# Graph attention on one core: the mask matmuls in four column groups, next to the weighted sums

## The edit

Each mask matmul with a stationary of 128 keys becomes four matmuls with 32 keys each, at the four column positions of the array, as the weighted sums have them. The moving operand and the output are the same in total. In the turn, all row scores now come before the masks, and the two masks and the two halves of the weighted sums alternate: mask, half, mask, half.

```diff
+            def in_groups(out, stationary, moving, start):
+                for lo in range(0, 128, VW):
+                    last = pe.matmul(out[lo:lo + VW], stationary[:, lo:lo + VW], moving, start=start, stop=True,
+                                     tile_position=(0, lo), skip_group_check=True)
+                return last
...
                 for r in range(BLOCKS):
-                    last = pe.matmul(tile_ps[half][:, r // 2, r % 2 * HALF:(r % 2 + 1) * HALF],
+                    last = in_groups(tile_ps[half][:, r // 2, r % 2 * HALF:(r % 2 + 1) * HALF],
                                      pen[:, pen_slot(chunk, r), t * ROWS:t * ROWS + WIDE],
                                      diag[:, chunk % 2, r, 2 * half:2 * half + 2, :].rearrange("p e n -> p (e n)"),
-                                     start=False, stop=True, skip_group_check=True)
+                                     False)
                 last.then_inc(tile_masked, 1)
...
                     for row in rows[0:2] if not shared else []:
                         row_score(*row)
                     tile_score(chunk, t, 1)
+                    for row in rows[2:] if not shared else rows:
+                        row_score(*row)
+                    tile_mask(chunk, t, 0)
                     if before[0] >= 0:
                         weigh(*before, 0)
-                    tile_mask(chunk, t, 0)
-                    for row in rows[2:] if not shared else rows:
-                        row_score(*row)
                     tile_mask(chunk, t, 1)
                     if before[0] >= 0:
                         weigh(*before, 1)
```

## The program it belongs to

```python
feats = jnp.einsum('bnf,hfo->bhno', h, kernel)
f_self = jnp.einsum('bnf,hfd->hbnd', h, attention_kernel)
f_other = jnp.einsum('bnf,hfd->hbdn', h, attention_kernel_2)
scores = jnp.einsum('hbnd,hbdm->hbnm', f_self, f_other)        # (4, 8, 3000, 3000)
masked = a_h * scores
masked = jnp.where(masked >= 0, masked, 0.2 * masked) / jnp.sqrt(jnp.float32(ATT))
masked = masked + jnp.where(a_h == 0, jnp.float32(-1000000000.0), jnp.float32(0.0))
attn = jax.nn.softmax(masked, axis=-1) * jnp.where(a_h == 0, 0.0, 1.0)
node_features = jnp.einsum('bhnm,bhmo->bhno', jnp.transpose(attn, (1, 0, 2, 3)), feats)
x = _layernorm(x + relu(node_features + bias))                 # reshaped to (8, 3000, 64)
```

## Baseline

| | before |
|---|---|
| time, median of 3 runs | 4695.11 us (4694.99 to 4696.69) |
| time of the profiled execution | 4695.54 us |
| its span | 4693.7 us |
| TensorE matmul busy | 4641.4 us (99%), 42108 instructions |
| TensorE weight load busy | 2476.7 us (53%) |
| ScalarE busy | 4368.1 us (93%) |
| VectorE busy | 3243.8 us (69%) |
| GpSimd busy | 939.0 us (20%) |
| granted TensorE clock | 0.997 of full speed |

### Profiler output for the unedited kernel

The page is one execution under the profiler, slowest core; times in us unless marked ns, Lnnn a source line. Parts: engine busy times, 40 slices in busy tenths (PEclk is TensorE's granted clock), DMA queues, the critical chain, the costliest instruction groups (busy, mean ns, idle before and its releaser), DMA issues.

```text
span 4693.7 us, 106628 instructions
## 1 busy us (share of the span) xinstructions
PE 4641.4 (99%) x42108; PEld 2476.7 (53%) x42108; DVE 3243.8 (69%) x10301; ACT 4368.1 (93%) x4641; POOL 939.0 (20%) x930
## 2 busy tenths in 40 slices
PE   8999999999999999999999999999999999999997
PEld 2555555555555555555555555555555555555553
DVE  7776777767777767777677766777667776676660
ACT  1999999999999999999999999999999999999997
POOL 4121112111221112111211221122211221112110
PEclk9999999999999999999999999999999999999999
DMA  6334233343332433225332353233523334233210
GB/s 155 92 86 99 65 84 89 89 87 78 89 93 67 102 80 90 74 67 108 87 83 69 84 113 77 69 85 82 114 63 74 83 93 101 60 79 88 73 31 5
DMA packets 309446, 388.08 MB, mean 83 GB/s; under 512 B 211280, under 2 KB 257360, under 8 KB 308944
## 3 DMA queue, kind: packets, MB, share of 16 engines
q1 hardware_dynamic: 305100, 372.22, 33.3%
q10 hardware_dynamic: 3844, 9.04, 0.8%
HBM read 346.60 MB, written 24.58 MB: 79 GB/s over the span
## 4 chain that ended last, share of the span: by engine, by line
PE 95%; ACT 2%; SPq 1%; DVE 1%; issue 1%; DMA 0%; POOL 0%; ACTq 0%; POOLq 0%; DVEq 0%
PE sums_ps L839 27%; PE tile L808 23%; PE tile L821 23%; PE row L788 20%; ACT tile L543 1%; SPq L256 1%; ACT probs L551 1%; DVE unread L604 1%; PE row L760 0%; PE row L768 0%; PE row L733 0%; PE row L797 0%; SPq L330 0%; DMA w_v<-in_L_gnn_kernel 0%; DMA k_sb<-k_sb 0%
## 5 line engine op out<-in xcount | busy, mean ns | idle before, releaser
L604 DVE CUSTOM_DVE_ANT_0 unread<-row,pen 125x500 bf16<-125x500 f32 x4608 | 2931.5, 675 | 1234.4 <-PE row L788 1231.1
L543 ACT ACTIVATE tile<-tile 125x1000 f32<-125x1000 f32 x2304 | 2171.9, 987 | 215.7 <-PE tile L808 155.7
L551 ACT ACTIVATE probs<-tile 125x1000 f32<-125x1000 f32 x2304 | 2193.6, 1001 | 82.8 <-PE tile L821 3.0
L839 PE MATMUL sums_ps<-probs,v_sb 125*32 125x250 f32 x18432 | 1453.5, 386 | 0.7 <-ACT probs L551 0.7
L808 PE MATMUL tile<-q_sb,k_sb 128*128 128x250 bf16 x9216 | 1387.5, 274 | 5.0 <-ACT probs L551 4.4
L788 PE MATMUL row<-k_sb,q_sb 128*128 128x500 bf16 x4608 | 1377.7, 380 | 2.8 <-DMA k_sb<-k_sb 2.3
L821 PE MATMUL tile<-diag,pen 128*128 128x250 bf16 x9216 | 1371.3, 270 | 7.3 <-DMA diag<-shift_parts_sb 2.4
L452 POOL TENSOR_SCALAR pen<-adj_in 125x1500 bf16<-125x1500 f32 x384 | 553.2, 1441 | 3533.9 <-DVE block_max L604 2494.7
L821 PEld LDWEIGHTS tile<-diag,pen 128*128 128x128 bf16 x9216 | 801.2, 97 | 778.7 <-ACT tile L543 466.4
L808 PEld LDWEIGHTS tile<-q_sb,k_sb 128*128 128x128 bf16 x9216 | 815.9, 98 | 748.8 <-ACT probs L551 429.4
L839 PEld LDWEIGHTS sums_ps<-probs,v_sb 125*32 125x32 f32 x18432 | 362.8, 108 | 479.3 <-issue 477.5
(11 more groups left out here) (55 smaller groups left out, 481.6 us busy)
## 6 DMA issues: line engine op xcount, KB each, us to landing
adj_in<-in_adj SPq DMA_DIRECT2D x374, 656.2 KB
adj_in<-in_adj SPq DMA_DIRECT2D x374, 76.2 KB
k_sb<-qk_parts SPq DMA_DIRECT2D x224, 93.8 KB, 5.0
q_sb<-qk_parts SPq DMA_DIRECT2D x96, 187.5 KB, 3.4
qk_parts<-parts SPq DMA_DIRECT2D x126, 125.0 KB
attended<-divided SPq DMA_DIRECT2D x768, 8.0 KB, 1.8
adj_in<-in_adj ACTq DMA_DIRECT2D x10, 656.2 KB
q_sb<-qk_parts SPq DMA_DIRECT2D x48, 125.0 KB, 3.5
```

Source lines behind the costliest of these rows:

```text
L543: act.activation(tile_ps[t % 2][0:ROWS, :, 0:SPAN], tile_ps[t % 2][0:ROWS, :, 0:SPAN], ACT.Prelu, scale=1.0 / SLOPE, alpha=SLOPE).then_inc ...
L551: act.activation(probs[0:ROWS, quad % 2, half, :, :, :].rearrange("p (k j) e n -> p k (j e n)", k=2), tile_ps[t % 2][0:ROWS, :, 0:SPAN], A ...
L604: dve.tensor_tensor_reduce(out=unread[:, n % RING, :], in0=row_ps[n % RING][0:ROWS, 0:SPAN], in1=pen[0:ROWS, pen_slot(chunk, r), g * SPAN: ...
L839: last = pe.matmul(sums_ps[VW * h:VW * h + VW, cols], v_sb[:, b % 2, h, t, :], probs[0:ROWS, quad % 2, h // 2, 2 * half:2 * half + 2, h % ...
```

## Forecast, written ahead of the run

TensorE was taken to set the 3.9 us steady turn, with ScalarE next. Removing shape changes gains 253 us, less 130 given back: 123 off 4695, so 4572, put at 4550 for overlap, between 4440 and 4760 us.

## Timing with the edit

Change in run time: -1.6%.

| | before | after |
|---|---|---|
| time, median | 4695.51 us (4 runs) | 4621.24 us (4619.65 to 4621.98, 4 runs) |
| ratio, 95% interval | | 0.9841 [0.9829, 0.9853] |
| profiled execution, its span | 4695.54, 4693.7 us | 4621.23, 4619.4 us |
| TensorE instructions (matmul or load) | 42108 | 69756 |
| granted TensorE clock | 0.997 | 0.994 |

The kernel is 74 us (1.6%) faster. 1152 turns at 0.16 us less would be 184 us, so about 110 us of the gain in the steady turn is lost in other turns. Both parts can be read from the trace: summed over all turns, the time above the steady turn was 67 us before and is 174 us now.

What follows compares the result with a forecast made beforehand.

Steps and rivals of the forecast that it cites:

- losses that overlap: The three give-backs against the 253 us gain, taken to overlap in part: likeliest case 4550 us instead of 4572.
- the same: Outcome class of the forecast for a kernel less than 2% faster: chance 0.05, beside faster 0.74 and slower 0.21.
- one pair of shape changes is 0.22 us, 253 us in all: TensorE's steady turn: one pair of array shape changes, in and out, about 0.22 us, goes in each of 1152 turns.
- small matmuls cost 0.03 us a half more, 70 us: Masks: sixteen 32-column weight loads replace four, with less stream to hide behind; 0.03 us a half, 70 us given back.
- the strongest way to a slower kernel: Small groups' weight loads unhidden, 0.05 us for each of eight sets a turn: 207 us more, 4900 us; slower 0.21.
- the fourth row score waits 0.03 us for its bank, 35 us: Row scores: fourth comes 1.07 us behind the first, whose slot frees after some 1.1; 0.03 us a turn, 35 us.
- turns with five row scores stall, 25 us: Turns holding five row scores instead of four were said to stall longer, giving back 25 us.

## Afterwards

### Why the prediction was right in its direction, and half the size in its gain

**The main cause.** The kernel became faster because the array goes from full width to four column groups and back once in a turn and not twice. With VectorE's reader of the row scores cut to half a row in both kernels, so that no bank of the ring is waited for in a steady turn, the turn fell from 3.91 to 3.65 us and the time from 4689.8 to 4448.9 us: 241 us. It takes both parts of the change: the new order alone made the kernel 204 us slower (4900.37 us), the column groups alone 19 us faster (4677.2 us), both together 74 us faster. So the same column groups are worth 19 us in the old order, where they leave the number of changes as it was, and 279 us in the new one, where they take a pair away. The new place of the row scores takes most of this back: the short reader is worth 172 us in the changed kernel, whose TensorE waits for VectorE, and 6 us in the kernel before.

**What was forecast.** 4550 us, between 4440 and 4760, which is 145 us under the kernel before; measured were 74. The sum behind it was 253 - 70 - 35 - 25 = 123 us. In the same terms the runs show 295 for the steady turn, nothing for the small matmuls, 115 for the wait and 110 for other turns, which leaves 70, near the 74 measured. That the forecast came so close is in part luck: two terms erred by 112 us to one side, two by 165 to the other. The last 22 us, from the sum's 4572 to 4550, were given for losses that overlap, and no run shows such a gain. With 1.6% the kernel is also less than 2% faster, by which measure it is "the same", and the forecast had given this a chance of 0.05.

**The step "one pair of shape changes is 0.22 us, 253 us in all" held.** The steady turn shows 0.26 us (3.91 to 3.65), 295 us if every turn had it. The whole program gave 241, since in a few turns VectorE's other work stands in the way even with the short reader: the turn with the shifts of the next chunk takes 4.5 us there and costs 39 us. The cost was rightly read from the same matmuls behind two different neighbours: 0.43 and 0.54 us. That it is the shape and not the type of the numbers shows in the kernel with the groups alone: bf16 matmuls in groups behind fp32 ones in groups took 0.43 us, behind bf16 ones at full width 0.54. The Trainium skill says in TensorEngine Tiling, section Key Properties, that changing the tiling mode drains TensorE; the trace agrees with 0.10 to 0.13 us for each change, and shows in addition that the first weight load behind one runs bare.

**The step "small matmuls cost 0.03 us a half more, 70 us" failed, harmlessly.** Sixteen matmuls of 32 columns took 0.43 us, as four of 128 did. With the groups alone the kernel was 0.4% faster. A single 32-column weight load is not much shorter in the records than a wide one (95 to 98 ns), but sixteen lay within 0.34 us, beside the matmuls. So the strongest way to a slower kernel (unhidden weight loads, 0.05 us a set, 4900 us) did not happen. The page TensorE: Matmul & The Clock Gate of the Trainium skill gives, in its section Measured speedup vs the span model, the duration of one matmul plus about 4 ns for each further tile; the trace agrees that a set of four costs hardly more than one matmul: four sets took 0.43 us, 0.108 each, as four wide matmuls did.

**The step "the fourth row score waits 0.03 us for its bank, 35 us" is what failed.** The mechanism was right and the size was not. The forecast set 1.09 us (0.41 to the reader's start, 0.68 for the reader) against 1.07 us between the first and the fourth row score. Both numbers were right: the reader was done 1.09 us behind the first row score. But the fourth started only 0.06 us after that, 1.15 us behind the first, and this way from VectorE's end back to TensorE was put at nothing. Its weight load, elsewhere 0.11 us ahead of its matmul, waited too and started with it. The pair takes 0.52 us for 0.42: 0.10 us a turn, 115 us in 1152 turns. A difference of 0.02 us between two numbers of about 1.1 carried the whole term.

**The step "turns with five row scores stall, 25 us" was right for these turns and too narrow.** In the trace the 40 such turns of the later chunks lost 17 us more than before, and the first chunk, which has five in most turns, 7 us. But about 110 us went in turns out of the steady pattern, and the turns with other work of VectorE stood in the sum with nothing. The largest is the turn in which VectorE makes the next chunk's shifts with six small operations: it took 3.9 us before and takes 4.7 now, and with the steady turn 0.16 us shorter this is 0.95 us a chunk, 45 us in 47 chunks. The next is the turn behind the division by the sums of the chunk before, 19 us. In the kernel before, the two pairs of row scores of a turn started 1.96 us apart, and this gap took up such delays; now they start 0.86 us apart, and a delay of VectorE reaches the masks behind the row scores.

**The one other order that was run does not settle it.** With the four row scores spread (one ahead of the scores, one between, two behind) the wait for the bank went, but the scores came 0.21 us later, and the masks waited for the leaky ReLU: 3.77 us a turn. The kernel took 4599.6 us, against 4621.2 in the changed order. So the turn is held between two chains: bank, reader, bank on VectorE's side, and scores, leaky ReLU, mask on ScalarE's.

### What to carry to other kernels

Count how often in a loop TensorE changes between full width and column groups, and read the price of a change from the same matmul behind two neighbours (here 0.43 and 0.54 us); giving a full-width product to the groups was free here (0.43 us either way), and paid only when the order put all grouped stretches side by side. Before moving work that a ring of buffers feeds to another engine, lay the distance between a use and the reuse of its bank against the reader's whole loop, the way of its signal back included (0.06 us here), and add the turns in which the reader has other work: their slack is spent as well. Where the two differ by a few hundredths of a microsecond, multiply by the number of turns and widen the range by that.

### What the runs showed of the hardware beyond this

VectorE's operation on a 128 by 16 tile (L647) took 169 ns at best, 275 ns in the mean before and 872 ns after. The timeline of the kernel after shows what stands beside a long one:

```profile
1999.65 1.44 POOL L452 TENSOR_SCALAR pen<-adj_in 125x1500 bf16<-125x1500 f32 x1 [4.08 <-DMA adj_in<-in_adj]
...
1999.79 1.32 DVE L647 TENSOR_SCALAR den<-turned 128x16 f32<-128x16 f32 x1
```

It ended about 0.03 us after GpSimd's 1.44 us operation. So did all 36 of its 48 executions that took over 0.4 us (27 to 30 ns behind the end of that operation), and before the change all 10 such. Four executions of the changed kernel that began 29 to 144 ns before GpSimd's operation kept their 169 to 173 ns. With the short reader in the changed kernel the mean was 171 ns: the two operations no longer met. The Trainium skill says in Trainium Architecture — The Big Picture, section What this means for kernel authors, that VectorE and GpSimd share a pair of SBUF ports under an exclusive lock, and the trace agrees with that; no run took GpSimd's operation away, so the lock as the cause is argued and not shown. With the new order alone the mean was 907 ns, with the groups alone 467, with the short reader in the kernel before 742: every change of when VectorE gets there moves the two operations onto or off each other. From before to after it is 0.6 us a chunk, 29 us of VectorE's time in all. It stands in the chain of turn 2, which lost 19 us; how much of these is due to it no run separates.
